# A decoder layer on one core: routing in groups of three batches, and the causal mask laid in 32 by 32 tiles

## The chip, the cores and the metric

One NeuronCore of one Trainium2 chip. The metric is the device time of one launch in microseconds; the median of several runs stands for a kernel.

## The reference

One pre-norm decoder layer on x of 8 batches by 112 tokens by 256, in fp32. Each of the three parts is added to x:

```python
def attn(x):                                   # 16 heads of 16, causal
    scores = q @ k.T / 4
    scores = where(tril(ones(112, 112)), scores, -inf)
    return softmax(scores) @ v @ Wo + bo
def xattn(x, ctx, mask):                       # ctx: 8 x 375 x 256
    energy = where(mask == 0, -1e20, q @ k.T)
    return softmax(energy / 16) @ v @ Wo.T + bo
def ffn(x):                                    # 8 experts, each token to its best 2
    scores = softmax(rms_norm(x) @ Wg.T); rw, sel = top_k(scores, 2)
    # the tokens of a batch and expert are put in order; per expert k, v, f = xe @ W[expert].T
    # gated slot attention in chunks of 64 over each list, 4 heads, 64 slots; masked to kept tokens
    # results weighted by rw, summed over a token's 2 experts, rms_norm, @ Wo
x = x + attn(layernorm(x)); x = x + xattn(layernorm(x), ctx, mask); x = x + ffn(layernorm(x))
```

## The kernel before

A planner in Python (`Plan`) runs a list scheduler over stages such as `("S", unit)` with costs and ranks (`COST`, `BIAS`, `SLACK`), and each engine executes its stages in the order that the planner gives; the eight PSUM banks are assigned by it too. Self attention has two units of eight heads for each batch, cross attention four units of four heads; a self-attention unit first writes the causal mask (0 or -1e30) into its four PSUM banks with a matmul by the identity in bf16, then adds the scores to it. After cross attention of a batch its tokens are routed: the counts of a group of batches (`PAIRS`) are made with matmuls of ones and of a strict triangle, VectorE works out the row of each token in the expert's list, and GpSimd scatters the tokens to DRAM, two indirect DMAs for a batch. The experts' lists are read in tiles of 128 rows in three stages, `LISTS`: three full tiles of the first 6 batches, two of the first 7, and the other 16 of all 8. The keys, values and gates of a tile are computed (`pkf`, `pvx`), stored to DRAM, gathered back for each batch, and scanned. What sets the order around the change is that the first tile's load (`gx`) waits for the scatters of batches 0 to 5, and that the first mask step waits for the load of the mask constant.

Of the kernel before, what the change touches and what calls it, by code (L numbers as in the profile page):

```python
# [4 lines left out]
NB, S, D, NK = 8, 112, 256, 375  # L5
KC, NC3 = 125, 3
NE = 8
GROUPS = ((0, 1, 2, 3, 4, 5, 6), (7,))
PAIRS = ((0, 1), (2, 3), (4, 5), (6,), (7,))
NG, NP = len(GROUPS), len(PAIRS)  # L10
# [24 lines left out]
C_CB = C_PP + NQ  # L35
C_BD = C_CB + 112
C_N = C_BD + 256
# [14 lines left out]
COST = {  # L52
# [14 lines left out]
        "cum": (0.17, 0.25), "drn": (0.33, 0.42), "fin": (0.34, 0.42), "fn": (0.4, 0.48), "hz": (0.8, 0.86),  # L67
# [24 lines left out]
        "stats1": (0.91, 0.88), "stats2": (0.84, 0.84), "xn0": (0.75, 0.73), "xn1": (0.76, 0.73)},  # L92
    "S": {"gx": (0.5, 0.5), "zero": (0.45, 0.45), "later": (0.7, 0.7), "kd": (0.35, 0.35), "out": (0.3, 0.3), "ldmask": (0.75, 0.75), "ldctx": (0.35, 0.35), "ldctxT": (1.8, 1.8)},
}
BIAS = {
    "T": {"G": 487, "R": 371, "Sc": -32, "Ss": -2291, "at": -524, "cb": 1875, "cnt": -421, "combine0": -377,
          "combine1": 618, "cross_q": 1588, "fT": -597, "fo": 3108, "idx": -316, "inf": 4000, "kTx": -28,
          "logits": -2133, "nrm0": 256, "nrm1": 1290, "okx1": -3267, "onT0": -400, "onT1": -1559, "oproj0": 1926,
          "oproj1": 1983, "ovx0": -23, "ovx1": -23, "pb": 67, "pkf": -1992, "pvc": -36, "pvs": 1073, "pvx": 538,
          "qgT": -3074, "regs": 37, "siT": 621, "stx": 174, "tm": -1667, "tpc": -3102, "tqs": 22, "v": 106,  # L100
# [9 lines left out]
          "kTx": -322, "late": 340, "oTc": -333, "onT0": -1681, "ones": 63, "q": -1427, "qTx": 25, "qe": 3375,  # L110
          "qgT": -1229, "qx": -218, "rwe": -259, "siT": 660, "sig": 1691, "sp": -144, "x": 1149, "xnT0": 52,
          "xnT1": -577, "xps": 404, "yT": -531},
    "P": {"W": 1670, "bq": 90, "fold": -281, "foldq": 388, "gk": 204, "mkb": -2054, "qTf": 267, "qg": 525,
          "qgf": 337, "scatter": 702, "set": -347, "stats0": -122, "stats1": -1834, "stats2": 1121, "xn0": -642,
          "xn1": 7},
    "S": {"gx": 1226, "kd": -44, "later": -1059, "ldctx": -275, "ldctxT": 81, "ldmask": 284, "out": -523, "zero": 65},
}
SLACK = {"T": 0.15, "V": 0.06, "A": 0.07, "P": 2.2, "S": 0.0}

# [13 lines left out]

STARTS = {"S": "row", "cross_q": "half", "stx": "wide", "at": "half", "tm": "half", "pv": "column"}
ENDS = {"S": "row", "cross_q": "half", "stx": "wide", "at": "half", "tm": "half", "pv": "column"}
# [7 lines left out]
class Plan:  # L143

    LAG = {"AP": 0.14, "AT": 0.145, "AV": 0.035, "PV": 0.04, "TA": 0.1, "TP": 0.27, "TV": 0.107, "VA": 0.035, "VP": 0.09,
           "VT": 0.146, "VV": 0.0, "PA": 0.1, "PT": 0.15}
    LANDS = {"later": 8.0, "zero": 8.0, "gx": 2.7, "gk": 3.3, "scatter": 3.0, "kd": 2.5, "ldmask": 4.0, "ldctx": 3.0, "ldctxT": 4.0}
    BOTH, SELF, CROSS = ("S", "max", "pv", "oT"), ("sb", "tq", "xp"), ("ex", "tp", "cp")
# [362 lines left out]
def decoder_kernel(nc, x, ctx, ctxT, mask, watt, bself, wx, wxvo, rows, wrouter, wmoe, wo_moe,  # L511
                   consts, out):
    f32, bf16, i32 = mybir.dt.float32, mybir.dt.bfloat16, mybir.dt.int32
    ALU, ACT, AX = mybir.AluOpType, mybir.ActivationFunctionType, mybir.AxisListType
    X = AX.X
    root = ExitStack()
    with root:
        def sbuf(stack, name, shape, dt=f32):
            return stack.enter_context(nc.sbuf_tensor(name, shape, dt))
# [10 lines left out]

        cst = sbuf(root, "cst", [128, C_BD])
        xbo = sbuf(root, "xbo", [S, NB, D])
# [66 lines left out]
        idb = sbuf(att, "idb", [128, 128], bf16)  # L599
        cmb = sbuf(att, "cmb", [S, 2, S], bf16)  # L600
        mki = sbuf(att, "mki", [S, 2, NK], i32)
# [132 lines left out]
        def _(e):  # L734
# [25 lines left out]
            e.dma_start(wqk[:, 1, :, :], watt[:, 1, :, :]).then_inc(l_wk, 16)  # L760
            e.dma_start(cst[:, C_CB:C_CB + 112], consts[:, C_CB:C_CB + 112]).then_inc(l_cm, 16)
            e.dma_start(wv[:, :, :], watt[:, 2, :, :]).then_inc(l_wv, 16)
# [16 lines left out]
            for what, t in order["S"]:  # L779
# [12 lines left out]
                elif what == "later":  # L792
                    e.wait_ge(t_S, turn[L_UNITS[t]] + 1)
                    if t == 0:
                        e.dma_start(wom[:, :, :], wo_moe).then_inc(l_wm[0], 16)
                    else:
                        e.dma_start(wm[:, (t - 1) * WC:t * WC], wmoe[t - 1]).then_inc(l_wm[(t - 1) // 4], 16)
                elif what == "kd":
                    e.wait_ge(v_kk, t + 1)
                    e.wait_ge(v_ls, 2 * t + 2)  # L800
                    e.dma_start(kd_d[128 * t:128 * t + 128, :], kd[:, t % RD, :]).then_inc(d_kd[t % RD], 16)
                elif what == "gx":
                    g = TG[t]
                    if t == 0:
                        e.wait_ge(l_zero, 16 * NB)
                    if t == GT0[g]:
                        e.wait_ge(v_li, 6 * g + 6)
                        for i in range(RY):
                            e.wait_ge(d_sc[i], 32 * len(range(i, LISTS[g][0], RY)))
                    if t >= RX:  # L810
                        e.wait_ge(t_xT, t - RX + 1)
                    e.load(first, eti[0:1, 0, t:t + 1])
                    row = e.snap(first, min_val=0, max_val=NE * CAP - 128)
                    e.dma_start(xs[:, t % RX, :], xs_d[bass.ds(row, 128), :]).then_inc(d_xs[t % RX], 16)
                else:
                    e.wait_ge(v_fin, NB + t + 1)
                    e.dma_start(out[t], x2[:, t, :]).then_inc(d_out, 16)
# [8 lines left out]
        def _(e):  # L826
            regs = [e.alloc_register(f"expert{t}") for t in range(NT)]

            def mm(o, l, r, start=True, stop=True):
                return e.matmul(o, l, r, start=start, stop=stop)  # L830

            def tr(o, i, n):
                return e.transpose(o, i, ident[0:n, 0:n])  # L833

            for stage in order["T"]:
# [45 lines left out]
                elif what == "S":  # L881
                    kind, b, g = stage[1]
                    n = turn[stage[1]]
                    if kind == "s":
                        if n == 0:
                            e.wait_ge(v_cst, 3)
                        e.wait_ge(v_qk, b + 1)
                        for j in range(4):
                            mm(ps[0:S, bks[j], 0:2 * S], idb[0:S, 0:S], cmb[:, :, :].rearrange("p a n -> p (a n)"), True, False)
                        for i in range(2):  # L890
# [241 lines left out]
        def _(e):  # L1132
# [38 lines left out]
            for stage in order["V"]:  # L1171
# [23 lines left out]
                elif what == "consts":  # L1195
                    e.wait_ge(l_id, 16)
                    e.tensor_copy(idb[:, :], ident).then_inc(v_cst, 1)
                    e.wait_ge(l_cm, 16)
                    e.tensor_copy(cmb[:, :, :], cst[0:S, C_CB:C_CB + S].unsqueeze(1).to_broadcast([S, 2, S])
                                  ).then_inc(v_cst, 1)  # L1200
                elif what == "qk":
# [645 lines left out]
def constants():  # L1847
# [27 lines left out]
    c[:, C_L5] = j[:, 0] <= 55  # L1875
    c[:, C_CB:C_CB + 112] = np.where(i[:, 0:112] > j, -1e30, 0.0)
    c[:, C_CE:C_CE + 8] = CAP * np.arange(8)[None, :]
# [48 lines left out]
```

## Time and profile before

| | |
|---|---|
| median of three runs | 412.28 us (409.46 to 413.51) |
| profiled execution | 413.91 us, span 412.1 us |
| PE busy | 389.5 us (95%) |
| DVE busy | 301.3 us (73%) |
| ACT busy | 287.8 us (70%) |
| POOL busy | 134.7 us (33%) |
| granted TensorE clock, mean | 0.989 |
| chain that ended last, by engine | PE 79%, DVE 10%, DMA 4%, issue 4%, ACT 2%, POOL 1% |

The span is the time from the first to the last instruction of the profiled execution. PE is TensorE's matmuls, PEld its weight loads, DVE VectorE, ACT ScalarE, POOL GpSimd. The chain is followed back from the last instruction, at each step to what released it. Self and cross attention take the time until about 220 us; expert tiles and the scans of the batches follow.

### The profile page before, as it was taken

The page shows a single profiled execution, that of the slowest core. Times are in us where ns is not written, and L with a number is a line of the kernel's source. Part 1 is how long each engine was busy: PE and PEld are TensorE (multiplying, and loading weights), DVE is VectorE, ACT ScalarE, POOL GpSimd, SP SyncE. Part 2 cuts the span into 40 slices and gives each one's busy share as a digit, 9 for nine tenths or more (in the row PEclk, how much of TensorE's full clock was granted, in tenths as well). Part 3 has the DMA queues.
Part 4 walks back from the last instruction along what each step waited for, and adds up shares of the span by engine and source line. Part 5 has one row for each costly group of instructions (what it writes and reads, how often), then busy time and mean ns, then how long its engine had stood idle before and what let it go on. Part 6 is the DMA issues. An engine that isn't in the chain of part 4 may idle for free.

```text
span 412.1 us, 11331 instructions
## 1 busy us (share of the span) xinstructions
PE 389.5 (95%) x3867; PEld 295.4 (72%) x3867; DVE 301.3 (73%) x985; ACT 287.8 (70%) x782; POOL 134.7 (33%) x193
## 2 busy tenths in 40 slices
PE   8899999999989999999997889997999999999994
PEld 6686787777777777777675556654668788888883
DVE  2878787769797778786785897893457876987651
ACT  4134858869679698999995677876785776667651
POOL 4503152023136444342022952341032244334220
PEclk9999999999999999999999999999899999999997
DMA  6959745434246330232002335455123122212101
GB/s 186 183 150 354 252 165 138 120 116 136 84 122 219 114 88 5 48 95 66 2 25 62 100 111 184 155 196 173 78 103 128 61 78 61 87 36 68 48 24 33
DMA packets 23207, 45.88 MB, mean 111 GB/s; under 512 B 2792, under 2 KB 14792, under 8 KB 23152
## 3 DMA queue, kind: packets, MB, share of 16 engines
q1 hardware_dynamic: 20704, 36.59, 29.4%
q0 software_dynamic: 2048, 7.34, 6.3%
q10 hardware_dynamic: 400, 1.22, 0.9%
q8 instruction: 33, 0.54, 0.5%
q14 instruction: 22, 0.18, 0.2%
HBM read 26.80 MB, written 18.35 MB: 110 GB/s over the span
## 4 chain that ended last, share of the span: by engine, by line
PE 79%; DVE 10%; DMA 4%; issue 4%; ACT 2%; POOL 1%; SPq 0%; DVEq 0%; ACTq 0%; POOLq 0%
PE ps L830 58%; PE ps L833 20%; DVE sc L1254 2%; DMA kv<-kd_d,idk 1%; DMA kd_d<-kd 1%; DMA xs<-xs_d 1%; DVE nms L1261 1%; DVE qkT L1209 1%; DMA xs_d<-y,idu 1%; DVE y L1287 1%; POOL xs_d L1790 1%; DVE kd L1437 0%; DVE sq L1308 0%; DVE kd L1443 0%; DVE oh L1361 0%
## 5 line engine op out<-in xcount | busy, mean ns | idle before, releaser
L1586 ACT ACTIVATE sc<-sc,nm 112x375 f32<-112x375 f32 x128 | 76.2, 613 | 4.0 <-DVE nm L1254 3.8
L1254 DVE CUSTOM_DVE_ANT_0 sc<-ps,mkb 112x375 f32<-112x375 f32 x128 | 65.0, 543 | 18.6 <-PE ps L830 18.5
L830 PE MATMUL ps<-wm,xsT 128*128 x168 | 60.4, 496 | 2.6 <-DVE eti L1366 1.5
L833 PEld LDWEIGHTS ps<-cst,sc 112*125 112x125 f32 x384 | 47.5, 188 | 10.5 <-issue 5.0
L833 PE MATMUL ps<-cst,sc 112*125 112x112 f32 x384 | 54.9, 280 | 0.0
L1594 ACT ACTIVATE pT<-ps 125x448 f32<-125x448 f32 x96 | 50.5, 551 | 2.9 <-PE ps L833 2.5
L830 PEld LDWEIGHTS ps<-wm,xsT 128*128 128x128 f32 x168 | 30.8, 193 | 22.1 <-issue 20.4
L1580 ACT ACTIVATE pT<-ps 112x448 f32<-112x448 f32 x32 | 16.7, 543 | 22.4 <-PE ps L833 22.0
L830 PE MATMUL ps<-cxT,cqT 32*112 32x375 f32 x256 | 28.5, 517 | 1.8 <-DVE nm L1254 1.3
L1261 DVE TENSOR_REDUCE nms<-ps 112x2 f32<-112x224 f32 x64 | 22.4, 384 | 9.9 <-PE ps L830 9.8
L1692 ACT ACTIVATE okb<-okb,sm 112x64 f32<-112x64 f32 x64 | 21.4, 337 | 9.1 <-DVE sm L1489 9.0
L1838 POOL TENSOR_TENSOR qg<-okb,dc 112x256 f32<-112x256 f32 x16 | 12.3, 770 | 44.6 <-ACT okb L1692 41.7
L830 PE MATMUL ps<-pT,cxp 125*32 125x112 f32 x768 | 24.5, 263 | 0.5 <-ACT pT L1594 0.5
L1790 POOL DMA_INDIRECT xs_d<-y,idu x16 | 16.4, 1025 | 25.9 <-DVE idu L1343 22.5
L1831 POOL DMA_INDIRECT kv<-kd_d,idk x16 | 15.3, 958 | 19.1 <-PE ps L830 8.9
L1437 DVE SCALAR_TENSOR_TENSOR kd<-ps,u 128x512 f32<-128x512 f32 x21 | 14.4, 686 | 9.6 <-DMA kd_d<-kd 5.3
L830 PEld LDWEIGHTS ps<-pT,cxp 125*32 125x32 f32 x768 | 17.4, 109 | 5.2 <-issue 1.4
L1239 DVE TENSOR_TENSOR scs<-ps,nms 112x448 f32<-112x448 f32 x32 | 19.8, 619 | 1.0
L1776 POOL TENSOR_SCALAR mkb<-mki 112x375 bf16<-112x375 int32 x8 | 12.2, 1526 | 25.1 <-DVE nm L1254 24.8
L1809 POOL TENSOR_SCALAR Wb<-cst,pos 112x224 bf16<-112x224 f32 x16 | 13.3, 844 | 20.5 <-issue 15.9
L1649 ACT ACTIVATE u<-ps 128x512 f32<-128x512 f32 x21 | 12.3, 588 | 11.0 <-PE ps L830 11.0
L830 PE MATMUL ps<-xnT,wqk 128*128 128x112 f32 x128 | 17.9, 298 | 1.0 <-ACT xnT L1566 1.0
(234 smaller groups left out, 943.8 us busy)
## 6 DMA issues: line engine op xcount, KB each, us to landing
kd_d<-kd SPq DMA_DIRECT2D x21, 384.0 KB, 2.7
xs_d<-xs SPq DMA_DIRECT2D x8, 896.0 KB, 5.2
wm<-in_wmoe SPq DMA_DIRECT2D x8, 768.0 KB, 4.3
cxp<-in_ctx SPq DMA_DIRECT2D x8, 420.4 KB
cxT<-in_ctxT SPq DMA_DIRECT2D x32, 93.8 KB, 3.5
xs<-xs_d SPq DMA_DIRECT2D x21, 128.0 KB, 2.1
mki<-in_mask SPq DMA_DIRECT2D x8, 164.1 KB, 3.9
out<-xbo SPq DMA_DIRECT2D x8, 112.0 KB, 1.9
```

The costliest lines, as they stand in the source:

```text
L830: return e.matmul(o, l, r, start=start, stop=stop)
L833: return e.transpose(o, i, ident[0:n, 0:n])
L1239: e.tensor_tensor(scs[:, i, :, :].rearrange("p (a g) n -> p a g n", a=2), ps[0:S, b0:b1 + 1:b1 - b0, 0:2 * S].rearrange("p a (g n) -> p a ...
L1254: e.tensor_tensor_reduce(sc[:, m % RS, j, :], ps[0:S, bk, 0:NK], mkb[:, b % 2, :], 1.0, 3e38, ALU.add, ALU.min, nm[:, m % RS, j:j + 1]).th ...
L1261: e.tensor_reduce(nms[:, m % 2, 2 * j:2 * j + 2], ps[0:S, bk, 0:2 * S].rearrange("p (g n) -> p g n", g=2), axis=X, op=ALU.max).then_inc(v_ ...
L1437: e.scalar_tensor_tensor(kd[:, t % RD, 0:512], ps[:, slot["pkf", t][0], 0:512], 0.0, u[:, r, :], ALU.min, ALU.subtract).then_inc(v_ls, 1)
L1580: e.activation(pT[0:S, n % RP, 4 * S * i:4 * S * i + 4 * S], ps[0:S, slot["tq", u_, i][0], 0:4 * S], ACT.Exp).then_inc(a_xp, 1)
L1586: e.activation(sc[:, n % RS, j, :], sc[:, n % RS, j, :], ACT.Exp, bias=nm[:, n % RS, j:j + 1], scale=-1.0).then_inc(a_ex, 1)
L1594: e.activation(pT[:, n % RP, 4 * S * i:4 * S * i + 4 * S], ps[0:KC, slot["tp", u_, i][0], 0:4 * S], ACT.Copy).then_inc(a_cp, 1)
L1692: last = e.activation(w, w, ACT.Exp, bias=s4[:, h:h + 1], accum_out=s4[:, 4 + h:5 + h])
L1790: e.indirect_dma_start(out=xs_d.ap(), out_offset=bass.IndirectOffsetOnAxis(ap=idu[:, k, b:b + 1], axis=0), in_=y[:, b % RY, :], in_offset= ...
L1831: e.indirect_dma_start(out=kv[:, t % RK, :], out_offset=None, in_=kd_d[0:128 * ((KDW[b] if b < len(KDW) else NT - 1) + 1), :], in_offset=b ...
```

## The change

The first six batches are routed in two groups of three. The causal mask is cut into four blocks of 32 queries, and each block lies in all four groups of 32 partitions; a new function `lay` writes it with sixteen matmuls of tiles of at most 32 by 32, in place of four of 112 by 112. The mask constant is four times as large and is first loaded to the place of the experts' weights (`wm`), so the first load of the late weights waits until VectorE has copied the mask. The costs, ranks and slacks of the planner have new values, and with them the order of stages on all engines; whether a unit's first matmul changes the tile mode (`STARTS`) has a new name.

```diff
-PAIRS = ((0, 1), (2, 3), (4, 5), (6,), (7,))
+PAIRS = ((0, 1, 2), (3, 4, 5), (6,), (7,))
...
-C_BD = C_CB + 112
+C_BD = C_CB + 448
...
-    "T": {"pb": (0.1, 0.26), "idx": (0.48, 0.68), "sta": (0.19, 0.28), 
-        "G": (0.43, 0.6), "R": (0.87, 1.03), "Sc": (0.74, 0.9), "Ss": (0.98, 1.15), "at": (0.49, 0.65),
+    "T": {"pb": (0.1, 0.26), "idx": (0.17, 0.24), "sta": (0.19, 0.28), 
+        "G": (0.43, 0.6), "R": (0.87, 1.03), "Sc": (0.74, 0.9), "Ss": (0.8, 0.97), "at": (0.49, 0.65),
...
-    "S": {"gx": (0.5, 0.5), "zero": (0.45, 0.45), 
+    "S": {"gx": (0.85, 0.85), "zero": (0.45, 0.45), 
...
 BIAS = {
-    "T": {"G": 487, "R": 371, "Sc": -32, "Ss": -2291, "at": -524, "cb": 1875, "cnt": -421, "combine0": -377,
+    "T": {"G": 316, "R": -2228, "Sc": -3113, "Ss": -3824, "at": -547, "cb": 422, "cnt": 3102, "combine0": -942,
...
-SLACK = {"T": 0.15, "V": 0.06, "A": 0.07, "P": 2.2, "S": 0.0}
+SLACK = {"T": 0.07, "V": 0.36, "A": 0.0, "P": 2.66, "S": 0.0}
...
-STARTS = {"S": "row", "cross_q": "half", "stx": "wide", "at": "half", "tm": "half", "pv": "column"}
+STARTS = {"S": "small", "cross_q": "half", "stx": "wide", "at": "half", "tm": "half", "pv": "column"}
...
-    LANDS = {"later": 8.0, "zero": 8.0, "gx": 2.7, "gk": 3.3, ...
+    LANDS = {"later": 8.0, "zero": 8.0, "gx": 2.3, "gk": 4.2, ...
...
-        cst = sbuf(root, "cst", [128, C_BD])
+        cst = sbuf(root, "cst", [128, C_CB])
...
-        cmb = sbuf(att, "cmb", [S, 2, S], bf16)
+        cmb = sbuf(att, "cmb", [128, 4, S], bf16)
...
-            e.dma_start(cst[:, C_CB:C_CB + 112], consts[:, C_CB:C_CB + 112]).then_inc(l_cm, 16)
+            e.dma_start(wm[:, 0:C_BD - C_CB], consts[:, C_CB:C_BD]).then_inc(l_cm, 16)
...
                     if t == 0:
+                        e.wait_ge(v_cst, 3)
                         e.dma_start(wom[:, :, :], wo_moe).then_inc(l_wm[0], 16)
...
+            def lay(bks):
+
+                for j in range(4):
+                    for c in range(4):
+                        w = min(32, S - 32 * c)
+                        p = slice(32 * ((j + c) % 4), 32 * ((j + c) % 4) + w)
+                        mm(ps[32 * c:32 * c + w, bks[j], 0:2 * S].rearrange("p (a n) -> p a n", a=2), idb[p, p],
+                           cmb[p, c, :].unsqueeze(1).to_broadcast([w, 2, S]), True, False)
...
                         e.wait_ge(v_qk, b + 1)
-                        for j in range(4):
-                            mm(ps[0:S, bks[j], 0:2 * S], idb[0:S, 0:S], cmb[:, :, :].rearrange("p a n -> p (a n)"), True, False)
+                        lay(bks)
...
                     e.wait_ge(l_cm, 16)
-                    e.tensor_copy(cmb[:, :, :], cst[0:S, C_CB:C_CB + S].unsqueeze(1).to_broadcast([S, 2, S])
-                                  ).then_inc(v_cst, 1)
+                    e.tensor_copy(cmb[:, :, :], wm[:, 0:4 * S].rearrange("p (c n) -> p c n", c=4)).then_inc(v_cst, 1)
...
-    c[:, C_CB:C_CB + 112] = np.where(i[:, 0:112] > j, -1e30, 0.0)
+    for k in range(4):
+        c[:, C_CB + 112 * k:C_CB + 112 * k + 112] = np.where(i[:, 0:112] > 32 * k + j % 32, -1e30, 0.0)
```

## Rows read from the trace of the kernel before

**Rows 1.** TensorE's timeline, 96 to 112 us: start, duration, engine, line, operation, records.

```profile
102.95 0.78 PE L830 MATMUL ps<-pT,cxp 125*32 125x112 f32 x24
103.66 0.90 PE L830 MATMUL ps<-cxT,cqT 32*112 32x375 f32 x8
...
106.54 0.56 PE L830 MATMUL ps<-cmb,idb 112*112 112x224 bf16 x4 [0.22 <-issue]
107.03 0.66 PE L830 MATMUL ps<-qkT 32*112 32x112 f32 x16
```

**Rows 2.** Timeline of all engines, 212 to 224 us, with the idle time before.

```profile
215.22 0.94 POOL L1790 DMA_INDIRECT xs_d<-y,idu  x1 [0.30 <-issue]
...
216.47 0.94 POOL L1790 DMA_INDIRECT xs_d<-y,idu  x1 [0.30 <-issue]
...
222.09 0.41 PE L833 MATMUL ps<-cst,xs 128*128 128x128 f32 x2 [0.57 <-DMA xs<-xs_d]
```

**Rows 3.** Busy time of each engine in stretches, then clock, DMA share, GB/s.

```profile
0.00:10.00 10.00, 8.16 (x26) 6.40 (x27) 2.59 (x9) 4.43 (x4) 4.08 (x19) 1.00 0.69 183
...
225.00:412.00 187.00, 174.89 (x1253) 130.95 (x1251) 131.58 (x387) 121.28 (x391) 62.90 (x79) 0.98 0.29 95
```

More of the change, by code:

```diff
@@ L92 @@
         "stats1": (0.91, 0.88), "stats2": (0.84, 0.84), "xn0": (0.75, 0.73), "xn1": (0.76, 0.73)},
-    "S": {"gx": (0.5, 0.5), "zero": (0.45, 0.45), "later": (0.7, 0.7), "kd": (0.35, 0.35), "out": (0.3, 0.3), "ldmask": (0.75, 0.75), "ldctx": (0.35, 0.35), "ldctxT": (1.8, 1.8)},
+    "S": {"gx": (0.85, 0.85), "zero": (0.45, 0.45), "later": (0.7, 0.7), "kd": (0.35, 0.35), "out": (0.3, 0.3), "ldmask": (0.75, 0.75), "ldctx": (0.35, 0.35), "ldctxT": (1.8, 1.8)},
 }
 BIAS = {
-    "T": {"G": 487, "R": 371, "Sc": -32, "Ss": -2291, "at": -524, "cb": 1875, "cnt": -421, "combine0": -377,
[L97 to L100, printed above, removed]
[9 rows of a table removed]
-          "kTx": -322, "late": 340, "oTc": -333, "onT0": -1681, "ones": 63, "q": -1427, "qTx": 25, "qe": 3375,
-          "qgT": -1229, "qx": -218, "rwe": -259, "siT": 660, "sig": 1691, "sp": -144, "x": 1149, "xnT0": 52,
-          "xnT1": -577, "xps": 404, "yT": -531},
@@ L113 @@
[L113 to L116, printed above, removed]
+    "T": {"G": 316, "R": -2228, "Sc": -3113, "Ss": -3824, "at": -547, "cb": 422, "cnt": 3102, "combine0": -942,
+          "combine1": -36, "cross_q": -208, "fT": -18, "fo": 1926, "idx": -10, "inf": 1248, "kTx": -237,
+          "logits": -13, "nrm0": -2604, "nrm1": 853, "okx0": 45, "okx1": -38, "onT0": -1394, "onT1": -498,
+          "oproj0": -745, "oproj1": -21, "ovx0": 771, "ovx1": 979, "pb": 235, "pkf": -773, "pvc": 356, "pvs": 57,
+          "pvx": 119, "qTx": 3821, "qgT": -64, "qk": -196, "regs": 523, "siT": 661, "sta": -20, "stx": -579,
[8 rows of a table added]
@@ new lines @@
+    "A": {"cpc": 1588, "cross_q": 222, "dre": -112, "es": -171, "exc": 2820, "fT": 70, "fs": -139, "kTx": 1805,
+          "late": -1053, "oTc": 39, "oTs": 963, "onT0": 120, "onT1": 37, "ones": 198, "q": -245, "qTx": -9,
+          "qe": 2324, "qgT": -68, "rwe": 87, "siT": 199, "sig": 320, "sp": 2537, "x": 139, "xnT0": 74, "xnT1": -674,
+          "xps": -147, "yT": 152},
+    "P": {"W": -50, "bq": -933, "fold": 1321, "foldq": -340, "gk": 66, "mkb": 222, "qTf": 230, "qgf": 115,
+          "scatter": -1075, "set": -112, "stats0": 279, "xn0": 11, "xn1": -397},
@@ L117 @@
+    "S": {"gx": 1726, "kd": 158, "later": 812, "ldctx": 365, "ldctxT": 712, "ldmask": -331, "out": -176, "zero": 608},
 }
-SLACK = {"T": 0.15, "V": 0.06, "A": 0.07, "P": 2.2, "S": 0.0}
+SLACK = {"T": 0.07, "V": 0.36, "A": 0.0, "P": 2.66, "S": 0.0}
 def kind(stage):
@@ L146 @@
            "VT": 0.146, "VV": 0.0, "PA": 0.1, "PT": 0.15}
-    LANDS = {"later": 8.0, "zero": 8.0, "gx": 2.7, "gk": 3.3, "scatter": 3.0, "kd": 2.5, "ldmask": 4.0, "ldctx": 3.0, "ldctxT": 4.0}
+    LANDS = {"later": 8.0, "zero": 8.0, "gx": 2.3, "gk": 4.2, "scatter": 3.0, "kd": 2.5, "ldmask": 4.0, "ldctx": 3.0, "ldctxT": 4.0}
     BOTH, SELF, CROSS = ("S", "max", "pv", "oT"), ("sb", "tq", "xp"), ("ex", "tp", "cp")
```

19 rows, old and new, of tables (BIAS, COST) are left out of this document.

## The prediction

> TensorE sets the pace until about 225 us: it is over 95% busy from 20 us on, and the chain of waits runs mostly through its matmuls. A shorter mask step in self attention should therefore be paid back almost whole.
>
> The mask step is four 112-row bf16 matmuls, which hold TensorE for 0.49 us (106.54 to 107.03) [rows 1]. It becomes sixteen matmuls on 32 by 32 tiles, of which each row of the tile grid and each column is used in turn. The nearest row for narrow tiles side by side is the one with 24 records of 125 by 32 in 0.71 us, 30 ns each [rows 1]. Sixteen at 30 ns would be 0.47 us: no gain. But those stream fp32 over all 125 rows, four abreast; the new ones need a quarter of the array's rows and one bf16 pass, so more can run together. I estimate 15 to 20 ns each, 0.3 us a unit, and 0.17 us saved. Over 16 units that is -2.7 us.
>
> Against it: the mask constant grows from 57 to 229 KB. At the 183 GB/s of the first 10 us [rows 3] the loads behind it land 0.9 us later. TensorE is 84% busy there, so about half reaches the end: +0.5 us.
>
> Groups of three put six scatters, not four, between the last index and the first expert gather. They follow each other every 1.25 us [rows 2], so the gather comes 2.5 us later. TensorE waited 0.57 us for that gather [rows 2] while it still had cross attention to do, so some of the delay is hidden by other work: +1.0 us. One routing step less saves VectorE and TensorE some 0.7 us together, of which about 0.3 us counts. The new order in the part behind 225 us, 187 us long with 12 us of TensorE idle [rows 3], may give or take 3 us; I lean to a small gain, -1.0 us.
>
> Sum: -2.7 + 0.5 + 1.0 - 0.3 - 1.0 = -2.5 us, so 409.8 us.
>
> The strongest way to the other side: the small tiles run no denser than 30 ns and each of the six scatters is waited for, so that nothing stands against the 2.5 us of the gather, the 0.9 us of the load and 1 us of a poorer order: 416.7 us.
>
> Likeliest 409.8 us, range 404.5 to 415.0. Chances: faster by over 1% 0.37, within 1% 0.43, slower by over 1% 0.20.

## The result, and the profile after

The change made the kernel slower by 2%. The ratios here and below leave out the few executions in a second, slower state (422.72 us among those of after), so they differ a little from the ratio of the medians.

| | before | after |
|---|---|---|
| median | 410.81 us (408.44 to 413.51, 10 runs) | 418.48 us (417.32 to 422.72, 10 runs) |
| ratio | | 1.0198, 95% interval 1.0159 to 1.0238 |
| profiled execution | 413.91 us, span 412.1 us | 414.93 us, span 412.9 us |
| its mean granted TensorE clock | 0.989 | 0.968 |
| PE, DVE, ACT, POOL busy | 389.5, 301.3, 287.8, 134.7 us | 389.1, 301.4, 285.9, 134.4 us |

The two profiled executions lie closer together than the medians: the one of before is longer than its 10 timed runs, and the one of after is shorter than its 10. So the trace of after shows where time went, and not all of it. Its mean clock does not tell the whole of that difference either: two timed executions of after had as high a clock, 0.968 and 0.969, and took 417.99 and 418.67 us. The busy times hardly moved. What moved is the clock. Over the executions of after its mean was 0.955 to 0.969; over 26 of before, taken beside the experiments, 0.986 to 0.998.

The page of after, its clock line (the span in 40 slices, tenths of full speed):

```profile
PEclk9999999999999999999975799999999999999997
```

Before, the same line had no slice below 8 but the last. The chain that ended last could be followed over less than a third of the span here (PE 27%, three others 1% each), so the reading goes by stretches and timelines.

TensorE's timeline of after, the mask step and the scores behind it (it answers to [rows 1]):

```profile
97.73 0.31 PE L830 MATMUL ps<-cmb,idb 32*32 32x224 bf16 x16
97.97 0.66 PE L830 MATMUL ps<-qkT 32*112 32x112 f32 x16
```

From the start of the one to the start of the other it is 0.24 us, against 0.49 us before. Sixteen matmuls in 0.24 us are 15 ns each on average, but they do not follow one another. The page "TensorEngine Tiling (Array Packing)" of the Trainium skill, section "Available Configurations", lists a division of the array into sixteen tiles of 32 by 32. The trace agrees: each record is 0.26 us long and the whole group of sixteen 0.31 us, so all sixteen begin within about 0.05 us, some 3 ns apart, and run side by side.

GpSimd's timeline of after (it answers to the first part of [rows 2]):

```profile
211.50 1.01 POOL L1797 DMA_INDIRECT xs_d<-y,idu  x1 [11.82 <-DVE idu L1350]
...
217.80 0.94 POOL L1797 DMA_INDIRECT xs_d<-y,idu  x1 [0.30 <-issue]
218.81 0.19 POOL L1754 TENSOR_SCALAR st<-st 112x1 f32<-112x1 f32 x1
219.08 0.57 POOL L1758 TENSOR_TENSOR st<-st,epow 112x1 f32<-112x1 f32 x1
```

Six scatters, two for each of batches 3 to 5, now stand in one block from 211.5 to 218.7 us; before, four stood from 212.7 to 217.4 us. Behind them on the same engine stands the variance step of batch 6 (`st`), without which its routing can't begin.

TensorE's timeline of after over the same stretch, and up to the first expert matmuls:

```profile
210.15 0.69 PE L833 MATMUL ps<-cst,sc 112*125 112x112 f32 x4 [0.43 <-DVE cum L1339]
211.42 0.23 PE L830 MATMUL ps<-lst,cst 56*56 56x1 f32 x2 [0.58 <-DVE lst L1360]
212.04 1.07 PE L830 MATMUL ps<-pT,cxp 125*32 125x112 f32 x24 [0.39 <-DVE xbo L1288]
...
217.07 1.35 PE L830 MATMUL ps<-pT,cxp 125*32 125x112 f32 x24 [0.72 <-ACT pT L1601]
...
220.93 0.60 PE L833 MATMUL ps<-cst,on 112*128 112x112 f32 x2 [0.97 <-DVE on L1278]
222.13 2.02 PE L830 MATMUL ps<-fo,onT 128*112 128x256 f32 x4 [0.60 <-ACT onT L1617]
...
228.68 0.23 PE L830 MATMUL ps<-mb,ltb 112*112 112x8 bf16 x1 [1.50 <-DVE mb L1328]
...
228.81 0.66 PE L833 MATMUL ps<-cst,xs 128*128 128x128 f32 x2
...
232.31 3.88 PE L830 MATMUL ps<-wm,xsT 128*128 x8
```

Three things are to be seen. The gathered tile (`xs`) was not waited for at all, where before TensorE waited 0.57 us for it. One small wait follows another, on VectorE and ScalarE. And from 212 us on the same work takes almost twice as long: a projection (`fo,onT`) takes 2.02 us. In the trace of before it took 1.09 us:

```profile
224.21 1.09 PE L830 MATMUL ps<-fo,onT 128*112 128x256 f32 x4
225.14 3.60 PE L830 MATMUL ps<-wm,xsT 128*128 x8
```

Busy time by stretch, after (engines, then clock, DMA share, GB/s; the last row answers to [rows 3]):

```profile
208.00:212.00 4.00, 2.64 (x46) 2.14 (x46) 2.84 (x15) 3.97 (x12) 0.50 (x1) 1.00 0.00 0
212.00:216.00 4.00, 3.96 (x40) 3.39 (x40) 1.40 (x7) 2.38 (x6) 3.09 (x4) 0.55 0.30 91
216.00:220.00 4.00, 2.77 (x30) 1.74 (x29) 0.01 (x1) 0.81 (x2) 2.88 (x5) 0.50 0.29 88
...
228.00:232.00 4.00, 3.15 (x12) 2.41 (x13) 3.13 (x18) 2.79 (x9) 1.06 (x2) 0.50 0.00 0
...
225.00:412.90 187.90, 176.74 (x1261) 133.81 (x1261) 132.34 (x401) 121.91 (x398) 63.40 (x79) 0.96 0.29 95
```

TensorE was busy 2.64 of 4 us between 208 and 212 us, and then ran at 0.50 of its clock, 1.2 GHz, until about 233 us. The first expert matmul starts at 232.31 us, 7.2 us later than before, although TensorE had been ahead: the last score matmuls of cross attention began at 205.60 us in after and at 211.21 us before. From the first expert matmul to the end it took 180.6 us in after (412.9 - 232.3) and 187.0 us before (412.1 - 225.1). In these two executions, then, the part behind that matmul did not cost after its time. In it the trace of before had a clock of 0.73 from 285 to 290 us, around a wait of 2.47 us for a gather (`kv`) that ended at 287.45 us; the longest wait for one in after was 0.60 us.

```profile
285.00:290.00 5.00, 2.55 (x8) 2.06 (x9) 0.69 (x1) 4.19 (x9) 0.00 (x0) 0.73 0.33 132
```

### The profile page after: what moved, and what is told of

The parts are those of the page before. It is cut to its first block and busy times, and to the rows that moved or that the text cites. A ratio compares the mean times of both kernels' runs of the same rounds, so it can differ in the third digit from the quotient of the medians.

```text
span 412.9 us, 11721 instructions
## 1 busy us (share of the span) xinstructions
PE 389.1 (94%) x4065; PEld 294.4 (71%) x4065; DVE 301.4 (73%) x979; ACT 285.9 (69%) x782; POOL 134.4 (33%) x193
## 5 line engine op out<-in xcount | busy, mean ns | idle before, releaser
L1593 ACT ACTIVATE sc<-sc,nm 112x375 f32<-112x375 f32 x128 | 74.6, 611 | 0.6 <-DVE nm L1261 0.5
L1261 DVE CUSTOM_DVE_ANT_0 sc<-ps,mkb 112x375 f32<-112x375 f32 x128 | 62.9, 544 | 12.1 <-PE ps L830 11.7
L830 PE MATMUL ps<-wm,xsT 128*128 x168 | 59.5, 495 | 1.8 <-DVE cum L1339 0.6
L833 PE MATMUL ps<-cst,sc 112*125 112x112 f32 x384 | 57.9, 287 | 0.4 <-DVE cum L1339 0.4
L833 PEld LDWEIGHTS ps<-cst,sc 112*125 112x125 f32 x384 | 49.1, 192 | 12.8 <-issue 6.4
L1601 ACT ACTIVATE pT<-ps 125x448 f32<-125x448 f32 x96 | 51.5, 544 | 8.8 <-PE ps L833 8.5
L830 PE MATMUL ps<-pT,cxp 125*32 125x112 f32 x768 | 25.7, 269 | 1.3 <-ACT pT L1601 0.7
L1756 POOL TENSOR_SCALAR st<-st 112x1 f32<-112x1 f32 x16 | 3.8, 238 | 45.7 <-DVE st L1193 45.5
L1778 POOL TENSOR_SCALAR wm<-wm,bqk 128x768 f32<-128x768 f32 x16 | 14.3, 906 | 13.3 <-DMA wm<-in_wmoe 13.1
```

Of the source, the lines that this page charges most:

```text
L1261: e.tensor_tensor_reduce(sc[:, m % RS, j, :], ps[0:S, bk, 0:NK], mkb[:, b % 2, :], 1.0, 3e38, ALU.add, ALU.min, nm[:, m % RS, j:j + 1]).th ...
L1593: e.activation(sc[:, n % RS, j, :], sc[:, n % RS, j, :], ACT.Exp, bias=nm[:, n % RS, j:j + 1], scale=-1.0).then_inc(a_ex, 1)
L1601: e.activation(pT[:, n % RP, 4 * S * i:4 * S * i + 4 * S], ps[0:KC, slot["tp", u_, i][0], 0:4 * S], ACT.Copy).then_inc(a_cp, 1)
```

## The experiments

Theory A: the loss is TensorE's halved clock, brought by gaps in the new order. Theory B: the later scatters hold up the expert tiles. Theory C: the small tiles bring the clock down. In the two kernels that change the grouping alone, all other stages keep their order on every engine and their PSUM banks, as the lists are given to the planner outright.

**The small mask tiles alone, in the kernel before and its order**

```diff
-                            mm(ps[0:S, bks[j], 0:2 * S], idb[0:S, 0:S], cmb[:, :, :].rearrange("p a n -> p (a n)"), True, False)
+                        lay(bks)
...
-            e.dma_start(cst[:, C_CB:C_CB + 112], consts[:, C_CB:C_CB + 112]).then_inc(l_cm, 16)
+            e.dma_start(wm[:, 0:C_BD - C_CB], consts[:, C_CB:C_BD]).then_inc(l_cm, 16)
...
```

The mask constant, its copy and the wait ahead of the late weights are those of the change too.

> The kernel before, in its own order, with the sixteen small mask matmuls alone. A small-tile step took 0.25 us on TensorE in the trace of after and the old one 0.49 us, so 16 units should give 3.9 us where TensorE sets the pace. Theory A (the loss is TensorE's halved clock between 212 and 233 us, brought about by the new order): about 407 us, 1% faster than before, with the clock as before. Theory C (the small tiles themselves bring the clock down, since they fill less of the array): 412 us or more, with a longer stretch at the halved clock.

Measured: 407.87 us against 409.44 us for before beside it, ratio 0.9941 (0.9913 to 0.9969), mean clock 0.987 to 0.997 over ten executions. Theory C falls. The gain is 1.6 us by the medians and 2.4 us by the ratio, less than the 3.9 us of TensorE time. In the trace of this kernel the last score matmuls of cross attention began 1.95 us earlier than before (209.26 against 211.21 us). Then TensorE waited longer for the first gather, 1.38 us against 0.57 us, the clock was 0.80 and 0.77 in the two stretches of 4 us from 220 us, the projection took 1.91 us, and the experts began at 223.99 us, 1.2 us earlier than before:

```profile
220.97 0.41 PE L834 MATMUL ps<-cst,xs 128*128 128x128 f32 x2 [1.38 <-DMA xs<-xs_d]
...
222.28 1.91 PE L831 MATMUL ps<-fo,onT 128*112 128x256 f32 x4
223.99 4.51 PE L831 MATMUL ps<-wm,xsT 128*128 x8
```

**Threes alone, in the kernel before and its order**

```diff
-PAIRS = ((0, 1), (2, 3), (4, 5), (6,), (7,))
+PAIRS = ((0, 1, 2), (3, 4, 5), (6,), (7,))
+ORDER = {...}   # the planner's order of before, without the first count, and with scatters placed where they are ready
```

> The kernel before with the first six batches routed in threes alone; all other stages hold their old order and banks. Theory B (the six scatters between the last index and the first gather hold up the expert tiles, and all that follows): 417 to 419 us, with the first expert matmul at 230 us or later. Theory A (the halved clock is what costs, and threes as such do not bring it): 411 to 414 us, the first expert matmul some 2.5 us later than 225.1 us, and no stretch at the halved clock ahead of it.

Measured: 417.21 us, ratio 1.0194 (1.0139 to 1.0249), clock 0.979 to 0.982. The time is Theory B's, and so is the first expert matmul, 230.27 us; Theory A missed both, and it had no halved clock for threes alone. But the trace shows another way than Theory B's. The chain of waits of this kernel:

```profile
218.90 0.94 POOL xs_d L2399
...
220.19 0.58 POOL st L2360
220.79 0.42 DVE y L1896
...
221.35 0.60 PE ps L1442 x2
```

and its TensorE timeline:

```profile
221.35 0.60 PE L1442 MATMUL ps<-cst,y 112*128 112x112 f32 x2 [3.08 <-DVE y L1896]
...
223.16 2.10 PE L1439 MATMUL ps<-wqm,yT 128*112 128x264 f32 x4
```

TensorE waited 3.08 us for batch 6's normalised tokens (`y`), which waited for the variance step, which stood behind the sixth scatter. Then it ran at half its clock from about 220 to 230 us: the logits (`wqm,yT`) took 2.10 us, against 1.15 us before. The tile that the gather brings was not the one waited for. How much of the 7.8 us is the wait and how much the clock was not told apart.

**Pairs again, in the kernel after and its order**

```diff
-PAIRS = ((0, 1, 2), (3, 4, 5), (6,), (7,))
+PAIRS = ((0, 1), (2, 3), (4, 5), (6,), (7,))
+ORDER = {...}   # the planner's order of after, with the counts, picks and scatters placed where they are ready
```

> The kernel after with pairs again; all other stages hold the new order and banks. Theory B: back to 408 to 411 us. Theory A: 415 to 419 us, with TensorE at half its clock from about 212 us for some 20 us, as in after, since the order is what leaves the gaps there.

Measured: 418.42 us, ratio 1.0221 (1.0171 to 1.0271), clock 0.962 to 0.973. Pairs alone give nothing back in the new order. The time is Theory A's. The halved clock came near the end of attention, but from about 224 to 238 us and not from 212 us for 20 us, and also in two places near the start, which the trace of after didn't have; the first expert matmul came at 235.56 us:

```profile
12.00:16.00 4.00, 2.23 (x28) 1.50 (x24) 3.90 (x11) 0.76 (x2) 2.70 (x4) 1.00 1.02 209
16.00:20.00 4.00, 3.57 (x29) 3.27 (x30) 2.68 (x7) 1.48 (x4) 1.56 (x4) 0.50 1.06 207
...
28.00:32.00 4.00, 2.47 (x44) 1.65 (x42) 3.86 (x12) 0.62 (x2) 1.53 (x3) 1.00 0.48 147
32.00:36.00 4.00, 3.54 (x57) 3.00 (x58) 2.16 (x6) 1.75 (x5) 0.94 (x1) 0.63 0.96 286
```

In both places the stretch before the fall is one in which TensorE was busy 2.2 to 2.5 of 4 us. The second gap is in after as well:

```profile
28.71 0.59 PE L830 MATMUL ps<-pT,va 112*32 112x112 f32 x16 [1.91 <-issue]
```

ScalarE's timeline of after shows what stood there: three issues of late loads (`rw_sb`, `xbo`, `cst`) from 25.96 to 28.02 us, and behind them, at 28.07 us, the copy (`pT`) that this matmul needs.

**Idle matmuls where TensorE waited, in the kernel after**

```diff
+PADS = {("sta", 0): 10, ("pv", ("c", 7, 2)): 7, ("pv", ("c", 7, 3)): 12, ("nrm", 1, 7): 8, ("onT", 1, 7): 14,
+        ("oproj", 1, 7): 10, ("logits", 6): 10, ("cnt", 2): 20, ("logits", 7): 3}
...
                 for before in plan.held.get(stage, ()):
                     e.wait_ge(*freed(before))
+                for _ in range(PADS.get(stage, 0)):
+                    mm(ps[0:S, bk, 0:128], oneb[:, 0:S], oneb[:, :])
```

> The kernel after with 94 idle bf16 matmuls of 128 columns (ones by ones, overwritten at once by the stage's own result), put on TensorE ahead of nine stages from the first list's matmul to the last router's, where it waited in the trace of after. Theory A: the clock stays at full through 212 to 233 us, the first expert matmul starts near 226 us in place of 232.3 us, and the time is 408 to 411 us. Theory B (late scatters): the first expert matmul stays near 232 us and the time at 417 to 420 us, whatever the clock is.

Measured: 414.08 us, ratio 1.0138 (1.0075 to 1.0200), clock 0.976 to 0.988. In its trace the clock stayed at full through the end of attention, and the first expert matmul came at 229.25 us:

```profile
229.25 3.60 PE L843 MATMUL ps<-wm,xsT 128*128 x8
```

That is 3 us earlier than in after, where Theory A had forecast 6, and the time missed its 408 to 411 us. Theory B falls for after: the six scatters are as late as they were (the first at 212.6 us, against 211.5 us), and the first expert matmul still came earlier. The time fell by 0.6 points, which is not clear of the noise, as the intervals overlap (1.0159 to 1.0238 for after). The four executions are of two kinds: 411.05 and 412.27 us at a clock of 0.988, 415.89 and 416.17 us at 0.976. The profiled one, of the first kind, has a short stretch at the halved clock, from 30 to 34 us.

**More of them, at the start as well**

```diff
+        ("tq", ("s", 0, 0), 0): 13, ("tq", ("s", 0, 0), 1): 4, ("pv", ("s", 0, 0)): 9, ("pv", ("s", 1, 0)): 34,
+        ("S", ("c", 0, 1)): 12,
...
+                if stage in PADS:
+                    e.wait_ge(p_set, n_set)
```

The added wait is for GpSimd's first writes, among them the ones that the idle matmuls read.

> The kernel after with the 94 idle matmuls of the run before and 72 more ahead of five stages of the first 45 us, where TensorE waited too (1.9 us at 27 us, 0.7 us at 12 us). Theory D (the rest of the loss, some 4 us in most executions, is a second stretch at the halved clock that follows these early gaps): 408 to 411 us, a mean clock of 0.985 or more in nearly every execution, where after had 0.955 to 0.969. Theory E (only the stretch at 212 us costs; the rest is the waits themselves): no better than with the 94 alone, 414 us or more.

Measured: 411.15 us against 409.45 us, ratio 1.0058 (1.0019 to 1.0097), median clock 0.993, as in before, and 0.988 or more in eight of ten executions. Theory E falls. Theory D holds by the clock, and its time, 408 to 411 us, is missed by a hair. The kernel computes all that after computes and 166 matmuls more, and is 1.4 points faster than after, with intervals that lie apart. Here too time goes with the clock: 410.42 and 410.58 us at 0.996, 414.82 us at 0.984, 416.68 us at 0.976. Its stretches at the end of attention:

```profile
208.00:212.00 4.00, 3.57 (x54) 3.08 (x53) 3.17 (x15) 3.97 (x12) 0.00 (x0) 1.00 0.00 0
212.00:216.00 4.00, 3.58 (x58) 3.04 (x58) 2.23 (x12) 3.11 (x8) 2.68 (x3) 1.00 0.19 58
216.00:220.00 4.00, 3.00 (x52) 2.37 (x51) 0.29 (x2) 1.08 (x3) 3.03 (x4) 1.00 0.31 91
```

**Batch 6's routing let through, in the kernel after**

The lists of stages, shortened to those that move; the steps of the same two stages on VectorE and ScalarE move with them:

```diff
 # GpSimd's order
-scatter 3, scatter 4, scatter 5, stats (2, 6)
+scatter 3, stats (2, 6), scatter 4, scatter 5
 # TensorE's order
-pv (c, 7, 3), nrm (1, 7), onT (1, 7), oproj (1, 7), yT 6, logits 6
+yT 6, pv (c, 7, 3), logits 6, nrm (1, 7), onT (1, 7), oproj (1, 7)
```

> The kernel after, threes and all, with the routing work of batch 6 let through earlier: its variance step on GpSimd stands between the scatters of batch 3 and batch 4 in place of behind all six, and its transpose and logits stand ahead of the last transposes of cross attention on TensorE, as they did before the change. Theory F (the block of six scatters held up batch 6's routing, which left TensorE without work in the last batch's chain, and that brought the clock down): no halved clock between 212 and 233 us, or a much shorter one, the first expert matmul at 225 to 228 us in place of 232.3 us, and 412 to 415 us. Rival: if the gaps are those of the last batch's own chain, the clock still falls and the time stays at 417 to 420 us.

Measured: 415.89 us, ratio 1.0138 (1.0081 to 1.0195), clock 0.969 to 0.973. This is 0.6 points better than after, again with intervals that overlap. It lies between the times that Theory F and its rival had forecast. Theory F misses: the first expert matmul still came at 232.40 us. Its waits were at the same place, and others opened behind them:

```profile
212.74 0.23 PE L1177 MATMUL ps<-lst,cst 56*56 56x1 f32 x2 [0.59 <-DVE lst L1707]
213.36 0.78 PE L1177 MATMUL ps<-pT,cxp 125*32 125x112 f32 x24 [0.39 <-DVE xbo L1635]
...
223.27 0.38 PE L1180 MATMUL ps<-cst,on 112*128 112x112 f32 x2 [1.56 <-DVE on L1625]
```

The clock was at 0.78 of full between 212 and 216 us and at 0.50 to 220 us, came up to 0.87 in the next 4 us, and was at 0.56 and 0.50 again until 232 us. So the held-up routing is not needed for the fall in after; the waits on VectorE around the first expert list are there first.

## Why the prediction was wrong

The forecast was 409.8 us with a range up to 415.0 us; the kernel took 418.48 us. It was counted down from 412.28 us, the median of three executions of the kernel before; ten of them had a median of 410.81 us, so the miss of the change itself is larger, 7.7 us slower in place of 2.5 us faster.

**The main cause.** The new order and the grouping in threes leave TensorE short of work at the end of attention (208 to 230 us), and the new order also near the start (10 to 30 us). TensorE's clock then falls from 2.4 to 1.2 GHz, and the work behind runs at half speed for a while. In the profiled execution of the changed kernel TensorE was busy 2.64 of 4 us between 208 and 212 us, and ran at half its clock from about 212 to 233 us. A projection of 1.09 us took 2.02 us, and the first expert matmul came at 232.3 us in place of 225.1 us. With idle matmuls put in those gaps and nothing taken away, the kernel fell from 1.98% over before to 0.58% over it, 411.15 us, and its median clock was back at 0.993. So 1.4 of the 2.0 points came back with no work taken away. The page "TensorE: Matmul & The Clock Gate" of the Trainium skill, section "What's actually happening", puts it as "the default state is throttled, and activity releases the throttle"; the trace agrees, as the granted clock is 1.00 or 0.50 in the stretches that lie within one state, and matmuls that did nothing useful kept it at 1.00. For the early gaps the evidence is weaker: in the profiled execution of the changed kernel the clock held there. It fell there in three of the kernels with the same order at the start, and idle matmuls in the early gaps took the kernel from 414.08 us, with those at the end of attention alone, to 411.15 us, with intervals that overlap a little.

**The mask step, sixteen small matmuls in place of four, forecast at -2.7 us: right in kind.** A step took 0.24 us, not the estimated 0.3 us, so 16 units save about 3.9 us of TensorE. With the small tiles and their larger constant alone the kernel was 1.6 us faster (407.87 us against 409.44 us; by the ratio of the executions 0.3 to 0.9%, or 1.3 to 3.6 us), where the forecast had -2.7 and +0.5 us. "Paid back almost whole" was too much for 3.9 us: the last scores of cross attention began 1.95 us earlier, and TensorE got to the experts 1.2 us earlier, as it then waited 1.38 us for the first gather and ran partly at half its clock. In the last part of cross attention (160 to 200 us) ScalarE was busy 38.4 of 40 us, and 38.2 before. That ScalarE took the rest was argued from this and not tried.

**The larger mask load, forecast at +0.5 us:** the wait for the load behind it (`wv`) was 0.30 us in the trace of the changed kernel, and neither the kernel before nor the one with the small tiles alone had one there. Small, as forecast. (The row that the forecast read has TensorE busy 8.16 of 10 us, which is 82% and not 84%; nothing hangs on it.)

**The grouping in threes, forecast at +1.0 us through a later gather of the first expert tile: the step that failed first.** Threes alone, in the old order, cost 7.8 us (417.21 us against 409.44 us). The count of six scatters 1.25 us apart was right, but what they hold up was looked for in the wrong place. GpSimd works in order, and the variance step of the next batch stood behind the sixth scatter; through it TensorE waited 3.08 us for batch 6's tokens, and it did not wait for the gathered tile. Behind that wait came the second part, some 10 us at half the clock. The prediction followed the scattered rows to the gather and did not ask what else was next in GpSimd's order. The routing step saved, forecast at -0.3 us, is within these 7.8 us; no run shows it by itself.

**The new order, forecast at -1.0 us with 3 us either way behind 225 us: the step that failed next, by its place, its sign and its size.** With pairs put back in the new order the kernel still took 418.42 us, though it kept the small mask tiles, which alone make it faster. So the new order is enough for the loss, as the threes alone are in the old one; the two costs don't add. In the traces the loss lies ahead of the part that the forecast looked at: from the first expert matmul to the end it took 180.6 us in the changed kernel and 187.0 us before. The prediction took a new order for waits moved about, at a fixed rate of work. What a wait on TensorE costs by way of the clock was no term of the sum. It could have been: the trace of before has a wait of 2.47 us for a gather, and a clock of 0.73 from 285 to 290 us around it.

**The way to the slower side, 416.7 us,** was near in time and wrong in its reasons: it had small tiles that gain nothing, at 30 ns each (they took 15 ns each on average), and a first expert load that is waited for (in the changed kernel it wasn't). Its price came near by chance.

**What stays open.** With the clock held, the changed kernel is still 0.6% over before, though its mask step is shorter. Idle matmuls, the waits that remain and the larger share of routing ahead of the first expert tile all stand in that rest; they were not told apart. Letting batch 6's routing through earlier gave 0.6 points, not clear of noise, and did not keep the clock up, so which of the waits around 210 us sets off the fall was not pinned down. Nor was it shown why the profiled execution of the changed kernel was 2.4 us faster than the fastest of its ten timed ones.

## What to carry to other kernels

When stages are put in blocks on an engine that works in order, look at what stands next on that engine, and not only at who uses what the block makes. A reordering has to be costed with the clock in it: read the granted clock behind each wait of TensorE in the trace, and count a new wait with the slowed stretch that follows. If the busy times of all engines stay and the time grows, compare the mean granted clock first; idle matmuls in the gaps are a cheap test of it.

## What the runs showed of the hardware that was not expected

Sixteen bf16 matmuls of 32 by 32 by 224, four on each of four PSUM banks from four different groups of rows, begin some 3 ns apart, last 0.26 us each and take 0.24 us for all until the next group begins; four of 112 by 112 by 224 take 0.49 us.

A fall of the clock came behind waits that were each under 1 us. In the changed kernel it fell behind waits of 0.43, 0.58 and 0.39 us within 2.5 us, and stayed at 0.50 until about 233 us, though TensorE was busy 2.5 to 4.0 of each 4 us. In the kernel before TensorE was busy 1.52, 1.41, 1.52 and 0.94 of each 2 us between 216 and 224 us, and the clock stayed at 1.00. Whether it falls also differs from one execution to the next: near 30 us the clock held in the trace of the changed kernel and fell in those of three kernels with the same order there.
